# K and Q in two float32r parts, cross attention on two 64-row tiles, four slots a head in place of eight

### What does this kernel compute?

```python
# x (4, 256, 256), ctx (4, 4096, 192), 16 heads of 16
q = (layernorm(x) @ Wq + bq), k = (ctx @ Wk + bk), v = (ctx @ Wv + bv)   # split in heads
attn = einsum('bhqd,bhkd->bhqk', q, k) * 16 ** -0.5
attn = softmax(clip(attn, -10000, 10000))
x = x + einsum('bhqk,bhkd->bqhd', attn, v) @ Wo + bo
x = x + self_attention(layernorm(x))
x = x + experts(layernorm(x))                                            # weights from the top 2 of 8
```

### What was edited?

K and Q are kept as two float32r parts in float32 storage instead of three bf16 parts. In cross attention the keys of a head lie on two 64-row halves of the partitions, 2048 keys in each, with the queries in both; each matmul of `maxima` and `scores` now contracts 64 rows, of the lower or the upper half. A slot (`d`) holds what two slots held, in another order: one `maxima`, two `scores`, two value groups, one `maxima`, two `scores`. The maximum's split moves from VectorE to GpSimd in five operations, the flag is found on TensorE, and the division of four heads is done at once.

```diff
@@ build_program
-        k_parts = dram("k_parts", (3, NH, DH, S), BF16)
-        q_parts = dram("q_parts", (3, NH, DH, T), BF16)
+        k_parts = dram("k_parts", (2, NH, DH, S), F32)
+        q_parts = dram("q_parts", (2, NH, DH, T), F32)
...
@@ project_inputs
-        parts = sb("kparts", [P, 2, 3, FC, KB], BF16)
-        rest = sb("krest", [P, 2, FC, KB], F32)
+        parts = sb("kparts", [P, 2, 2, FC, KB], F32R)
...
             for c in range(FC):
-                sp.dma_start(kd[n // 8, :, :, c, bass.ds((n % 8) * KB, KB)], parts[:, p, :, c, :]).then_inc(s_store[p], 16)
+                sp.dma_start(kd[n // 8, :, :, c, bass.ds((n % 8) * KB, KB)],
+                             parts[:, p, :, c, :].bitcast(F32)).then_inc(s_store[p], 16)
...
-                    wait(pe, s_rest, 2 * (n - 2) + c + 1)
+                    wait(pe, s_low, 2 * (n - 2) + c + 1)
...
                     act.wait_ge(s_k, 2 * n + c + 1)
                     act.copy(parts[:, p, 0, c, :], psum[:, 2 * p + c, :]).then_inc(s_hi, 1)
-                for c in range(FC):
-                    act.wait_ge(s_rest, 2 * n + c + 1)
-                    act.copy(parts[:, p, 1, c, :], rest[:, p, c, :]).then_inc(s_mid, 1)
...
                 for c in range(FC):
                     v.wait_ge(s_hi, 2 * n + c + 1)
-                    wait(v, s_mid, 2 * (n - 2) + c + 1)
-                    wait(v, s_low, 2 * (n - 2) + c + 1)
-                    v.tensor_tensor(rest[:, p, c, :], psum[:, 2 * p + c, :], parts[:, p, 0, c, :],
-                                    ALU.subtract).then_inc(s_rest, 1)
-                for c in range(FC):
-                    v.wait_ge(s_mid, 2 * n + c + 1)
-                    v.tensor_tensor(parts[:, p, 2, c, :], rest[:, p, c, :], parts[:, p, 1, c, :],
+                    v.tensor_tensor(parts[:, p, 1, c, :], psum[:, 2 * p + c, :], parts[:, p, 0, c, :].bitcast(F32),
                                     ALU.subtract).then_inc(s_low, 1)
...
@@ cross_attention
-        ROWS = PARTS + 4
-        k_st = [sb(f"k_st{n}", [ROWS, S], BF16) for n in range(BUFS)]
-        q_st = [sb(f"q_st{n}", [ROWS, T], BF16) for n in range(BUFS)]
+        HALF = S // 2
+        SHIFT = 2 * DH
+        k_st = [sb(f"k_st{n}", [P, HALF], F32R) for n in range(BUFS)]
+        q_st = [sb(f"q_st{n}", [P, T + 2], F32R) for n in range(BUFS)]
+        q_max = [sb(f"q_max{n}", [P, T], F32R) for n in range(BUFS)]
...
+        OUT_COL = T + 4
+        KQ_LOADS = 12
...
             def period(i, r):
-                for jj in range(8):
-                    slot(i, r, jj)
+                for d in range(4):
+                    slot(i, r, d)
...
-
-
-            return (i, r + 1, jj), (i, r - (jj < 3), (jj - 3) % 8), (i, r - 1 - (jj < 5), (jj - 5) % 8)
+        def scores_of(r, d):
+
+            return r - (d < 2), (d - 2) % 4
+
+        def values_of(r, d):
+
+            return r - 1 - (d < 3), (d - 3) % 4
...
             def load(i, b):
                 h = BUFS * i + b
-                for m in range(3):
-                    first, count = (0, 3, 5)[m], 3 - m
-                    rows = slice(first * DH, (first + count) * DH)
-                    sp.dma_start(k_st[b][rows, :], k_parts[m:m + 1, h].broadcast_to([count, DH, S])).then_inc(s_kq[b], 16)
-                    sp.dma_start(q_st[b][rows, :], q_parts[0:count, h]).then_inc(s_kq[b], 16)
+                for half in range(2):
+                    base, cols = 64 * half, slice(half * HALF, (half + 1) * HALF)
+                    sp.dma_start(k_st[b][base:base + 2 * DH, :].bitcast(F32),
+                                 k_parts[0:1, h, :, cols].broadcast_to([2, DH, HALF])).then_inc(s_kq[b], 16)
+                    sp.dma_start(k_st[b][base + 3 * DH:base + 4 * DH, :].bitcast(F32),
+                                 k_parts[1, h, :, cols]).then_inc(s_kq[b], 16)
+                    for dst in (q_st[b], q_max[b]):
+                        sp.dma_start(dst[base:base + 2 * DH, 0:T].bitcast(F32), q_parts[:, h]).then_inc(s_kq[b], 16)
+                        sp.dma_start(dst[base + 3 * DH:base + 4 * DH, 0:T].bitcast(F32), q_parts[0, h]
+                                     ).then_inc(s_kq[b], 16)
                 wait(sp, s["pv"], 8 * (h - BUFS + 1))
                 sp.dma_start(v_st[b][:], v_heads.rearrange("b h p c w -> (b h) p (c w)")[h]).then_inc(s_vl[b], 16)
...
+
+                outside, hi, low = (m_parts[:, :, k] for k in range(3))
+                g.wait_ge(s["raw"], h + 1)
+                wait(g, s["turned"], h)
+                g.tensor_tensor(square_m[:], raw_m[:, r % 2, :], raw_m[:, r % 2, :], ALU.mult).then_inc(s["cut"], 1)
+                g.tensor_scalar(cut_m[:], raw_m[:, r % 2, :], INSIDE, -INSIDE, ALU.min, ALU.max).then_inc(s["cut"], 1)
+                g.tensor_scalar(hi, raw_m[:, r % 2, :], INSIDE, -INSIDE, ALU.min, ALU.max).then_inc(s["cut"], 1)
+                g.wait_ge(s["cut"], 3 * (h + 1))
+                g.tensor_tensor(low, cut_m[:], hi, ALU.subtract).then_inc(s["parts"], 1)
+                g.tensor_scalar(outside, square_m[:], INSIDE * INSIDE, None, ALU.is_gt).then_inc(s["parts"], 1)
+
+            def slot(i, r, d):
+                if d == 0:
+                    shift(i, r)
...
-            def maxima(i, r, jj):
+            def maxima(i, r, m):
...
+                wait(pe, s["m_read"], 8 * h + m - 1)
+                qc, kc = m // 4, m % 4
+                for half in range(2):
+                    rows = slice(64 * half, 64 * half + 64)
+                    mm = pe.matmul(psum[:, M_BANK + 2 * (m % 2) + half, :], q_max[b][rows, qc * P:qc * P + P],
+                                   k_st[b][rows, kc * 512:kc * 512 + 512], start=True, stop=True)
                 mm.then_inc(s["m_ready"], 1)
...
-            def scores(i, r, jj, odd):
+            def scores(i, r, j):
...
+                half = j % 2
+                rows = slice(64 * half, 64 * half + 64)
+                if j < 2:
...
                 wait(pe, s["exp"], 16 * h + j - 1)
                 for k in range(2):
-                    c = 2 * j + k
-                    mm = pe.matmul(psum[:, S_BANK + j % 2, k * T:k * T + T], k_st[b][:, c * P:c * P + P],
-                                   q_st[b][:, :], start=True, stop=True)
+                    c = 2 * (j // 2) + k
+                    mm = pe.matmul(psum[:, S_BANK + half, k * T:k * T + T], k_st[b][rows, c * P:c * P + P],
+                                   q_st[b][rows, 0:T], start=True, stop=True)
                 mm.then_inc(s["s_ready"], 1)
...
-            def values(i, r, jj):
+            def values(i, r, n):
...
                 for g in range(4):
-                    c = 4 * jj + g
-                    mm = pe.matmul(psum[32 * g:32 * g + VW, PV_BANK, 0:T], v_st[b][:, c * VW:c * VW + VW],
-                                   probs[:, r % 2, c * T:c * T + T], start=(jj == 0), stop=(jj == 7))
+                    c = 4 * n + g
+                    key = (g // 2) * (NC // 2) + 2 * n + g % 2
+                    mm = pe.matmul(psum[32 * g:32 * g + VW, PV_BANK, 0:T], v_st[b][:, key * VW:key * VW + VW],
+                                   probs[:, r % 2, c * T:c * T + T], start=(n == 0), stop=(n == 7))
                 mm.then_inc(s["pv"], 1)
...
             def turn_maxima(i, r):
...
+                pe.wait_ge(s["parts"], 2 * (h + 1))
...
+                for base in (SHIFT, 64 + SHIFT):
+                    for qc in range(2):
+                        mm = pe.matmul(psum[base:base + 4, MISC, T:T + 2], m_parts[:, qc, :], ones[:],
+                                       start=(qc == 0), stop=(qc == 1))
+                    for qc in range(2):
+                        mm = pe.matmul(psum[base:base + 4, MISC, qc * P:qc * P + P], m_parts[:, qc, :], identb[:],
+                                       start=True, stop=True)
                 mm.then_inc(s["turned"], 1)
...
-            def slot(i, r, jj):
-                of_max, of_scores, of_values = stages(i, r, jj)
-                maxima(*of_max)
-                if jj == 6:
+            def slot(i, r, d):
+                sr, su = scores_of(r, d)
+                vr, vn = values_of(r, d)
+                maxima(i, r + 1, 2 * d)
+                scores(i, sr, 4 * su)
+                scores(i, sr, 4 * su + 1)
+                if d == 1:
+                    turn_maxima(i, r)
+                values(i, vr, 2 * vn)
+                values(i, vr, 2 * vn + 1)
+                if d == 3:
                     output(i, r - 2)
-                scores(*of_scores, 0)
-                if jj == 2:
-                    turn_maxima(i, r)
-                values(*of_values)
-                scores(*of_scores, 1)
+                maxima(i, r + 1, 2 * d + 1)
+                scores(i, sr, 4 * su + 2)
+                scores(i, sr, 4 * su + 3)
...
+            def rows(i, r):
+                h, b = head(i, r), r % BUFS
+                if h is None:
+                    return
+                act.wait_ge(s["turned"], h + 1)
```

(196 more changed lines are left out.)

61 lines of the change are left out of this document (24 added, 37 removed).

### What did one profiled run look like?

The page is one execution under the profiler, slowest core; times in us unless marked ns, Lnnn a source line. Parts: engine busy times, 40 slices in busy tenths (PEclk is TensorE's granted clock), DMA queues, the critical chain, the costliest instruction groups (busy, mean ns, idle before and its releaser), DMA issues. The chain is left out here.

```text
span 1667.7 us, 36472 instructions
## 1 busy us (share of the span) xinstructions
PE 1530.9 (92%) x12088; PEld 938.3 (56%) x12088; DVE 1232.5 (74%) x2300; ACT 912.9 (55%) x1627; POOL 96.2 (6%) x62
## 2 busy tenths in 40 slices
PE   5988928999999999999999999978597999999999
PEld 4777703444444444444444444444375899999998
DVE  7999947888888888888888888745476655555554
ACT  2555606777777777777777777812272322222221
POOL 2222250000000000000000000002000000000000
PEclk9999958999999999999999999989698899999999
DMA  4999942222222222222222222112431111111100
GB/s 140 293 305 310 299 132 93 85 85 83 85 88 86 85 84 84 88 87 85 83 84 89 86 85 84 40 44 95 138 101 52 51 51 51 51 51 40 35 25 25
DMA packets 130295, 164.95 MB, mean 99 GB/s; under 512 B 12479, under 2 KB 104396, under 8 KB 124108
## 3 DMA queue, kind: packets, MB, share of 16 engines
q1 hardware_dynamic: 130252, 164.39, 32.2%
HBM read 111.34 MB, written 51.90 MB: 98 GB/s over the span
## 5 line engine op out<-in xcount | busy, mean ns | idle before, releaser
L676 DVE TENSOR_REDUCE mx<-psum 128x1 f32<-128x1024 f32 x512 | 623.6, 1222 | 122.4 <-PE psum L557 112.9
L643 ACT ACTIVATE probs<-psum 128x512 f32<-128x512 f32 x1024 | 609.5, 597 | 187.3 <-PE psum L574 142.8
L574 PE MATMUL psum<-q_st,k_st 100*128 100x256 bf16 x2048 | 397.0, 276 | 1.1 <-ACT q_st L658 0.3
L557 PE MATMUL psum<-k_st,q_st 96*128 96x512 bf16 x1024 | 312.4, 387 | 48.3 <-DMA q_st<-q_parts 40.6
L574 PEld LDWEIGHTS psum<-q_st,k_st 100*128 100x128 bf16 x2048 | 153.1, 100 | 331.7 <-issue 203.1
L590 PE MATMUL psum<-probs,v_st 128*17 128x256 f32 x4096 | 324.1, 385 | 0.6 <-ACT pv_sb L653 0.6
L1323 ACT ACTIVATE hid<-psum,b_cur 128x512 f32<-128x512 f32 x128 | 88.3, 690 | 251.9 <-PE psum L1291 235.0
L1303 PEld LDWEIGHTS psum<-w_parts,hid_parts 128*128 128x128 f32 x1536 | 185.4, 192 | 0.6
L1303 PE MATMUL psum<-w_parts,hid_parts 128*128 128x256 f32 x1536 | 185.6, 283 | 0.0
L1291 PE MATMUL psum<-x_parts,w_parts 128*128 128x512 f32 x768 | 180.8, 397 | 0.0
L1291 PEld LDWEIGHTS psum<-x_parts,w_parts 128*128 128x128 f32 x768 | 146.7, 192 | 31.0 <-issue 0.3
(11 more groups left out here) (166 smaller groups left out, 1617.7 us busy)
## 6 DMA issues: line engine op xcount, KB each, us to landing
k_parts<-kparts SPq DMA_DIRECT2D x64, 384.0 KB, 4.5
k_st<-k_parts SPq DMA_DIRECT2D x64, 384.0 KB
v_heads<-vals SPq DMA_DIRECT2D x16, 1088.0 KB, 8.0
v_st<-v_heads SPq DMA_DIRECT2D x64, 272.0 KB, 5.8
k_st<-k_parts SPq DMA_DIRECT2D x64, 256.0 KB
w<-in_e_w SPq DMA_DIRECT2D x16, 1024.0 KB, 5.1
ctx_a<-in_ctxT SPq DMA_DIRECT2D x32, 256.0 KB, 4.9
k_st<-k_parts SPq DMA_DIRECT2D x64, 128.0 KB
```

The lines of the kernel that those rows point to most:

```text
L557: mm = pe.matmul(psum[:, M_BANK + 2 * (jj % 2) + k, :], q_st[b][0:PARTS, qc * P:qc * P + P], k_st[b][0:PARTS, (kb + k) * 512:(kb + k + 1) ...
L574: mm = pe.matmul(psum[:, S_BANK + j % 2, k * T:k * T + T], k_st[b][:, c * P:c * P + P], q_st[b][:, :], start=True, stop=True)
L643: act.activation(probs[:, r % 2, j * 512:j * 512 + 512], psum[:, S_BANK + j % 2, :], ACT.Exp).then_inc(s["exp"], 1)
L676: v.tensor_reduce(mx[:, r % 2, jj:jj + 1], psum[:, M_BANK + 2 * (jj % 2):M_BANK + 2 * (jj % 2) + 2, :], AX.XY, ALU.max).then_inc(s["m_read ...
```

### What were the times without the change?

| quantity | before |
|---|---|
| device time, median of 3 runs (lowest to highest) | 1672.71 us (1671.24 to 1680.41) |
| span of the profiled execution | 1667.7 us |
| PE busy, share of the span | 1530.9 us, 92% |
| PEld busy | 938.3 us, 56% |
| DVE busy | 1232.5 us, 74% |
| ACT busy | 912.9 us, 55% |
| POOL busy | 96.2 us, 6% |
| row maxima of the cross attention on DVE (L676), one | 1222 ns, 512 of them |

### What was expected?

The prediction took a ring between TensorE and ScalarE to bound cross attention: 1672.7 us, plus some 70 us for ring and small matmuls over 64 heads, plus 10 us for projections, about 1750 us, range 1685 to 1815 us.

### What happened to the run time?

New time over old: 1.1186, so slower.

The changed kernel takes 1874.22 us (median of 4 runs, 1868.78 to 1877.04) against 1671.97 us for the kernel before: ratio 1.1186, 95% interval 1.1149 to 1.1223. It is slower by some 200 us. The profiled execution has a span of 1867.0 us.

The account below looks back on a forecast made before the run.

Parts of the forecast that it names:

- The ring: Cross attention: score products, exponentials and value groups wait on each other; 3.3 us a turn against 3.08, 0.9 us a head.
- the additional small matmuls: Cross attention on TensorE: six more small matmuls for the turned maxima, about 0.2 us a head.
- The step that failed: DMA engines taken as full in the projections; no term given for cross attention's loads of K and Q.
- The projections: Projections, DMA engines full: a stored key element grows from 6 to 8 bytes, about +10 us, though VectorE and ScalarE lose work.
- GpSimd, which now splits the maximum: Cross attention: what GpSimd takes over has a whole slot to finish and is off the ring's path; no time added.
- the two row tiles run side by side: Cross attention on TensorE: a maxima step falls from 0.44 to about 0.22 us, a score pair to some 0.4 us.
- The 10.5 us a head: Cross attention: TensorE's time a head from the side-by-side tiles alone, near ScalarE's 16 x 0.60 us plus copies.

### Why was the prediction right in direction and far too small?

Forecast were 1750 us, 1685 to 1815 us; measured were 1874.22 us. The main cause of the slowdown is that two limits of cross attention rose above the 13.1 us a head of the kernel before; a head of the changed kernel took 15.99 us. One limit is the loads: those of K and Q that fill two row groups at once run on two DMA engines, at least two packets were under way for over 99% of the time between 420 and 1060 us, and that keeps a head near 15.8 us whatever order TensorE has (with the old order put back alone the kernel took 1858.38 us and a head 15.77 us). The other is the new order: with two value groups between one score pair and the next and none before the other, it makes a ring of 14.4 us a head (with each of these loads split into two of 16 rows, the same bytes, the kernel took 1769.99 us and most heads 14.4 us). With the loads split and, besides, one value group in each of the two gaps, the kernel takes 1651.04 us and a head 12.7 us, and both losses are gone.

- The ring. The prediction counted 3.3 us a turn and 0.9 us a head from it, 1.1 us with the additional small matmuls. Right: the turn is 3.40 us in the trace, four turns 14.36 us, 1.3 us a head over the kernel before, some 80 us over 64 heads against the 70 us counted. It was shown by moving one of the two value groups (and ScalarE's copy of the value sum with it), which, with the loads split, took heads from 14.4 to 12.7 us.
- The step that failed: the prediction took DMA for a limit only in the projections and priced cross attention's loads at nothing, without a reason. There the DMA share was low, 0.26 before and 0.24 after, but it is an average over 16 engines: K's broadcast load and Q's loads ran on two of them. By the packets' times these two carried an estimated 12 to 13 us a head before and 15 us after, since the queries are now loaded as float32 into two tiles. Splitting all these loads gave back 104 us; splitting K's alone 90 us and Q's alone 71 us. This is the missing term. It is not a sum with the ring's: the longer of the two counts, so putting back the old order alone gave 16 us, and doing so with the loads split 178 us.
- The clock was left out too. Cross attention had the full clock (2.4 GHz) before; in the changed kernel 0.91 of it was granted between 420 and 1060 us. After a wait of 2.18 us for the loads, for example, 0.56 was granted from 769.4 to 773.3 us, and two value groups that take 1.06 us at full clock took 1.91 us. The Trainium skill, "TensorE: Matmul & The Clock Gate", section "HAM oscillation — how this bites in real kernels", describes that waits for DMA between bursts of matmuls bring the clock down; the trace agrees at such places. Waits for loads are not all of it: with the loads split TensorE waited for none in this stretch, and for nothing longer than 0.5 us, yet the clock fell at times, to 0.97 in the mean. The eight heads in which it fell took some 26 us more in all than eight of 14.4 us. With the value groups apart as well it was 1.00. Why it fell without a wait for loads, and how much of the 200 us is the clock's own, stays open.
- The projections were counted at +10 us. Cross attention's first maxima came 4.4 us later: right in sign, small either way, though each key element grew by a third in the store.
- GpSimd, which now splits the maximum, was counted as free, and is: its five operations of some 0.2 us each run from 724.28 to 725.35 us in one head, and TensorE uses their result at 728.05 us.
- The prediction had the two row tiles run side by side, with 0.22 us for a maxima step and 0.4 us for a pair of score products. That they run together is borne out: the four products of a pair that did not wait took 0.24 us up to the next maxima (725.97 to 726.21), where two products took 0.23 to 0.31 us before. A maxima step took 0.33 us (725.64 to 725.97). The 10.5 us a head that this was to allow TensorE was reached by no run; 12.7 us was the least.

### What carries over to other kernels?

Count a transfer's cost on the DMA engines that carry it, not by the mean share: a load whose access pattern begins with a dimension of two ran on two engines, and an estimated fifth more on them passed the period of the whole pipeline while the mean share stood at 0.24. When matmul groups are put together to share the array, look at what lies between one refill of a double buffer and the next: the gaps have to be even, each about as long as the consumer needs. And where two limits lie close together, undoing one can show little (the old order put back alone gave 16 us of 200); undo both before calling a cause innocent.

### What did the runs show of the hardware beyond what was expected?

A DMA packet of 8 KB took some 0.315 us when two engines carried the load, and a median of some 0.71 us when the same bytes went over many engines at once; the split loads still won, since some 16 such packets were under way at a time and not two. The DMA share between 420 and 1060 us rose from 0.24 to between 0.45 and 0.53 for the same bytes a head in the kernels whose K loads were split, so that the share says little of how close the transfers are to a limit. An issue of a query load on SyncE, 0.35 us as a rule, took 3.24 us when the two engines were behind; with all loads split none took over 0.4 us between 420 and 1060 us.

A float32r weight load of 64 rows and 128 columns took 184 ns in the median in the changed kernel's maxima, against 98 ns for the bf16 one of 96 rows in the kernel before; what that is worth was not measured apart.
